# One-hots of the low source bits in pass 0: one comparison over 4 x 128 columns in place of four over 128

**Trace summary.** The page is one execution under the profiler, slowest core; times in us unless marked ns, Lnnn a source line. Parts: engine busy times, 40 slices in busy tenths (PEclk is TensorE's granted clock), DMA queues, the critical chain, the costliest instruction groups (busy, mean ns, idle before and its releaser), DMA issues.

```text
span 4360.7 us, 59517 instructions
## 1 busy us (share of the span) xinstructions
PE 2884.5 (66%) x18506; PEld 2396.8 (55%) x18506; DVE 1646.6 (38%) x5012; ACT 803.1 (18%) x1557; POOL 3076.5 (71%) x3155
## 2 busy tenths in 40 slices
PE   6999999999889997999934444444443333333333
PEld 5888888888767775666633333334333333333333
DVE  6777777777662225333321111111111212212212
ACT  1444444444431113112210000000000000000000
POOL 5777777777437773766557777777776777777776
PEclk8999999999999997999955555555555555555555
DMA  6666666666647774777522222222221121212121
GB/s 214 209 205 201 212 212 202 207 211 200 186 136 202 200 200 116 221 212 209 162 62 66 61 67 61 66 61 66 61 67 50 54 55 56 54 54 55 54 56 51
DMA packets 413051, 555.60 MB, mean 127 GB/s; under 512 B 67041, under 2 KB 287969, under 8 KB 412545
## 3 DMA queue, kind: packets, MB, share of 16 engines
q0 software_dynamic: 114112, 262.48, 21.4%
q1 hardware_dynamic: 277184, 264.23, 20.0%
q10 hardware_dynamic: 21506, 26.10, 1.8%
HBM read 450.01 MB, written 102.55 MB: 127 GB/s over the span
## 4 chain that ended last, share of the span: by engine, by line
POOL 37%; PE 36%; issue 13%; DMA 9%; DVE 3%; ACT 1%; DVEq 1%; POOLq 0%; ACTq 0%; SPq 0%
POOL work L525 37%; PE bank L995 12%; PE bank L1065 12%; DMA work<-table_rel,reli 8%; PE bank L981 3%; PE bank L732 2%; PE bank L720 2%; PE bank L1670 1%; PE bank L754 1%; DVEq L616 1%; PE bank L1245 0%; PE bank L367 0%; DMA work<-table_pre,srci 0%; PE bank L1475 0%; PE bank L1668 0%
## 5 line engine op out<-in xcount | busy, mean ns | idle before, releaser
L525 POOL DMA_INDIRECT work<-table_rel,reli x1664 | 1614.0, 970 | 566.3 <-issue 466.0
L1065 PE MATMUL bank<-work 128*128 128x72 f32 x3328 | 762.6, 423 | 1282.0 <-DMA work<-table_rel,reli 1282.0
L1065 PEld LDWEIGHTS bank<-work 128*128 128x128 f32 x3328 | 720.8, 328 | 1349.5 <-DMA work<-table_rel,reli 1349.5
L525 POOL DMA_INDIRECT work<-table_pre,srci x832 | 830.7, 998 | 266.5 <-issue 264.3
L1047 DVE TENSOR_TENSOR acc<-acc,bank 128x72 f32 x208 | 47.8, 230 | 1689.7 <-PE bank L1065 1689.7
L720 PE MATMUL bank<-w1a,work 128*128 128x256 f32 x1664 | 457.8, 401 | 43.6 <-DVE work L688 34.5
L995 PE MATMUL bank<-work,acc 128*128 128x360 f16 x2574 | 438.7, 317 | 29.6 <-DVE acc L1135 18.0
L525 POOL DMA_INDIRECT work<-table_mean,srci x312 | 301.7, 967 | 190.6 <-issue 94.3
L732 PEld LDWEIGHTS bank<-work 128*128 128x128 f32 x3328 | 409.0, 198 | 14.9 <-issue 9.5
L732 PE MATMUL bank<-work 128*128 128x64 f32 x3328 | 413.1, 279 | 5.1 <-ACT work L813 4.8
L525 POOL DMA_INDIRECT work<-table_gcn,srci x312 | 295.8, 948 | 111.0 <-issue 95.4
(11 more groups left out here) (259 smaller groups left out, 3038.5 us busy)
## 6 DMA issues: line engine op xcount, KB each, us to landing
work<-adj SPq DMA_DIRECT2D x104, 720.0 KB
adj<-X SPq DMA_DIRECT2D x130, 450.0 KB
work<-ea_cols SPq DMA_DIRECT2D x208, 256.0 KB
work<-adj SPq DMA_DIRECT2D x52, 810.0 KB
work<-table_rel,reli POOLq DMA_INDIRECT x1664, 2.5
work<-table_pre,srci POOLq DMA_INDIRECT x832
table_rel<-work ACTq DMA_DIRECT2D x25, 512.0 KB, 3.1
table_rel<-work SPq DMA_DIRECT2D x25, 512.0 KB, 2.9
```

What stands on the lines that cost most here:

```text
L525: pool.indirect_dma_start(into[:, u, :], None, tables[p], bass.IndirectOffsetOnAxis(ap=idx_of(p)[:, t:t + 1].bitcast(U32), axis=0)).then_i ...
L1065: mm = pe.matmul(bank[4 + n % LATE_BANKS][:, 0:PAIR_WIN], late_gat[n % LATE][:, u, :], late_hot[:, n % LATE_HOTS, u * PAIR_WIN:(u + 1) * P ...
```

**Starting point.**

| | before |
|---|---|
| time, median of 3 (lowest to highest) | 4369.54 us (4366.43 to 4370.8) |
| profiled execution: its time, its span | 4362.51 us, 4360.7 us |
| busy, share of the span: PE / DVE / ACT / POOL | 66% / 38% / 18% / 71% |
| chain that ended last, largest engines | POOL 37%, PE 36%, issue 13%, DMA 9%, DVE 3% |
| largest line of that chain | POOL work L525 37% |
| window 400 to 600 us (in pass 0): PE, DVE, POOL busy | 188.08, 148.33, 152.86 us of 200 |
| the same window: granted TensorE clock | 0.95 |
| gathers of pass 1 (`table_gcn`) on GpSimd, mean of one | 948 ns (x312) |

**Task.**

```python
# layer 0, edges (pass 0)
h = jnp.concatenate([x[row], edge_attr], axis=1)
h = jax.nn.relu(h @ W1a + b1a) @ W1b + b1b
summed = jax.ops.segment_sum(h, col, num_segments=x.shape[0])
cnt = jax.ops.segment_sum(jnp.ones((h.shape[0],), h.dtype), col, num_segments=x.shape[0])
agg = summed / jnp.maximum(cnt, 1.0)[:, None]
...
# layer 1: needs the out-degree of every node, then a sum over edges
deg_out = jnp.clip(jax.ops.segment_sum(ones_e, src, num_segments=N), 1.0)
h = node_feats * jax.lax.rsqrt(deg_out)[:, None]
agg = jax.ops.segment_sum(h[src], dst, num_segments=N)
...
# layer 2: a mean over edges; layer 3: two relational convolutions over edges
```

**Patch.** In `one_hot` the four `tensor_scalar` comparisons (bf16 in, bf16 out, 128 columns, a scalar per partition) become one `tensor_tensor` comparison over 512 columns, which reads the fp32 `iota` and the fp32 `src_lo`, both broadcast, and writes the same bf16 `hot_lo`. The signal `hot_ready` moves to it. `iota_b` has no reader left in pass 0.

```diff
@@ -629,10 +629,9 @@
             one_hot_of(dve, g, hot[:, hq, :])
             dve.tensor_tensor(hot_hi[:, hq, :, :], iota[:, 0:NT].unsqueeze(1).broadcast_to([P, U, NT]),
                               src_hi[:, bass.ds(g * U, U)].unsqueeze(2).broadcast_to([P, U, NT]), ALU.is_equal)
-            for u in range(U):
-                ins = dve.tensor_scalar(hot_lo[:, hq, u, :], iota_b[:, :], src_lo[:, bass.ds(g * U + u, 1)], None,
-                                        ALU.is_equal)
-            ins.then_inc(hot_ready, 1)
+            dve.tensor_tensor(hot_lo[:, hq, :, :], iota[:, :].unsqueeze(1).broadcast_to([P, U, P]),
+                              src_lo[:, bass.ds(g * U, U)].unsqueeze(2).broadcast_to([P, U, P]), ALU.is_equal
+                              ).then_inc(hot_ready, 1)
```

**Predicted.** The prediction took GpSimd's gathers to set the pace of pass 0, TensorE close behind. It took 15 us of shorter gathers off 4369.5 us, giving 4354 us, 8 times in 10 between 4332 and 4371.

**After the run.** Change in run time: +0.93%.

The changed kernel takes 4409.56 us, median of six runs (4405.0 to 4412.76), against 4368.80 us for the kernel before in the same comparison: a ratio of 1.0093, 95% interval 1.008 to 1.0106, or some 41 us slower. The profiled execution took 4422.15 us, some 13 us over the median, so its span is somewhat too long beside the times.

A forecast was written before the change was run, and what follows sets the result against it.

The forecast's parts named there:

- GpSimd paces pass 0: Pass 0: 832 gathers take 830.7 us and gaps 266.5 us, 1097 us for 208 groups; GpSimd hardly ever waits.
- The cost on VectorE: Pass 0: one comparison of about 0.68 us replaces 0.84 us a group, saving 33 us, by itself worth a few microseconds.
- The step that failed: Pass 0: the four tensor_scalar (L633) and gathers hinder each other, 1.73 us against 0.95; fp32 tensor_tensor mostly leave gathers alone.
- The 15 us gain: Pass 0 gathers: L633 causes about two thirds of a 28 ns excess, so 832 x 18 ns = 15 us goes.
- the rest of the excess: Pass 0 gathers: of the 28 ns excess over the last passes, L657 causes what L633 does not, about one third.
- The rival: New comparison takes longer or holds gathers its whole length: 18 ns more per gather, 4385 us; chance of slower 0.09.

**Why the prediction was wrong.**

The main cause: the new comparison reads both of its inputs from SBUF, and a gather of GpSimd that starts just before or beside it is held until it ends. These gathers set the pace of pass 0. They grew from 998 to 1059 ns each, 830.7 to 881.1 us over 832 of them, and the kernel from 4368.8 to 4409.6 us. With the same 512-column comparison reading its second operand from PSUM the gathers took 991 ns and the kernel 4360.0 us; with that operand in another SBUF tensor they took 1066 ns and the kernel 4417.5 us.

- **That GpSimd paces pass 0 was right.** It was read from gathers of 830.7 us and issue gaps of 264.3 us that left next to no wait for a free slot. Over five variants that changed the gathers by -23 to +89 us, the time changed by -27 to +86 us.
- **The cost on VectorE was right, and worth nothing.** One comparison of about 0.68 us a group was forecast in place of 0.84 us; measured were 681 ns each and 141.6 us in all, against 174.9. The 33 us turned into waiting: for gathered rows VectorE waited 189.0 us where it had waited 124.9.
- **The step that failed: which VectorE instructions hold up a gather.** The prediction laid a gather of 1.73 us at the door of the four tensor_scalar because they ran at its end, and said that fp32 tensor_tensor mostly leave gathers at 0.95 us. For these instructions it was the reverse. That gather ended 0.81 us after the end of the 200-column tensor_tensor ahead of them, the pattern of 45 of the 67 gathers over 1.1 us in the kernel before. The four were themselves lengthened, from about 0.73 to 0.92 us, and ended just after a gather; the prediction took this for a sign that they had stretched the gather. With this comparison and the 256-column one ahead of it reading an operand from PSUM, and the four tensor_scalar untouched, the gathers fell to 970 ns and the kernel took 4341.6 us. Gathers at 0.95 us that seemed to clear tensor_tensor ran beside the sum of L688, whose second input is in PSUM: two kinds of tensor_tensor had been taken for one. The 970 ns of the last passes cleared nothing either: 116 of their 126 gathers over 1.1 us start beside the comparison of L1025, a tensor_tensor with two SBUF inputs. It runs once for eight gathers, so the mean hides it; the gathers of pass 1 take 948 ns.
- **The 15 us gain had the wrong sign in consequence.** It credited the removal of the four tensor_scalar with 18 ns a gather, 15 us in all. Gathers that started beside them were only 3.8 us too long in sum; those that start beside the new comparison are 56.3 us too long. That the tensor_scalar that make the codes (L657) cause the rest of the excess was right in kind, but 10 ns a gather, some 8 us, was too little for them: it is 20.2 us, of which 17.0 stay when the comparisons behind them read PSUM.
- **The rival named the right mechanism and undersized it.** It said that the new comparison might hold the gathers for its whole length, and priced this at 18 ns a gather and 4385 us; measured were 61 ns and 4409.6 us. Over 200 groups 142 gathers end on the heels of the new comparison, two groups in three, and 56.3 us over these is 0.4 us each. It also prolongs the hold of the two comparisons ahead of it: gathers of 1.6 us stand in the timeline where the undisturbed ones take 0.95.

The Trainium skill, "SBUF — State Buffer", section "Who interferes with whom", says that a VectorE instruction with two SBUF inputs contends with a GpSimd instruction that reads SBUF, as its second input comes through an interface that both engines share. The pair of kernels that differ in that one operand, 4360.0 and 4417.5 us, agrees. The same section of the Trainium skill reports that in a probe tensor_tensor did not stall a DMA issued from GpSimd, and infers the reason: it takes the shared read side only, and the making of descriptors needs the write side. The indirect gathers here, whose row numbers lie in SBUF, were held beside it (1066 ns a gather against 991), so for them the measurement decides. That it is the reading of the row numbers that waits is likely, and no run shows it.

The same section of the Trainium skill counts `tensor_scalar` among the instructions that can take the shared ports in their fast modes. The longer ones of L657, with 600 and 900 columns, agree: they go with gathers that are 20.2 us too long in sum, and with the comparisons behind them reading PSUM 17.0 us are left. The four over 128 columns cost the gathers next to nothing (3.8 us), though they were themselves lengthened where a gather ended. Which modes these instructions ran in no run shows, and why the two differ is open.

**What to carry to other kernels.**

Where GpSimd's indirect DMAs set the pace, look at where both inputs of each VectorE instruction lie before merging or replacing one: a cheaper instruction that reads two SBUF tensors can cost more in held-up gathers than it saves, and here it took 0.16 us less a group and lost 41 us. Long `tensor_scalar` can hold gathers too, so count them by the trace and not by the kind of instruction. To find who holds a gather, do not ask what runs when it ends, but look for a fixed distance between its end and the end of something else. Time saved on an engine off the critical path is spent there in waiting.

**What the runs showed of the hardware that was not expected.**

- A gather can be held through a whole row of back-to-back instructions with two SBUF inputs, and it ends 0.81 to 0.82 us after the last: one of 2.54 us waited through six of them. It is not always so: in the changed kernel, of 26 gathers held beside the first of three such comparisons, 12 ended after the last and 14 after the first. What decides is open. Four short instructions are no better than one (4454.7 against 4409.6 us).
- The hold falls on the start of the gather. One that is past its first part was not disturbed: in the kernel with four tensor_tensor of 128 columns the gather from 602.66 us took 0.95 us, though the chain of comparisons began at 602.86 us, still within it.
- The rows of the new comparison show next to nothing of it: it took 681 ns with both inputs in SBUF and 676 ns with one in PSUM. Only GpSimd's rows tell the two apart. The four tensor_scalar of the kernel before do show their part: 0.91 to 0.92 us in the 114 groups where they ended just after a gather, 0.73 to 0.82 us in the others.
